# Q on 64 columns, later W0, index and w2 rows, R gathers in a row, and the product for P behind the first quarter of N13

### Which function is being tuned?

```
x = x + einsum('bct,bcd->bdt', x, W0[subjects]) + bias[subjects][:, :, None]
x = x + x @ W_base.T + scaling[e] * (((x @ Wt.T) @ A1[e].T) @ B_w[e].T) @ Wp.T      # e of 4, rank 16
x = x + einsum('bct,bcd->bdt', x, W2[conditions])
x = x + x @ W3.T + scalings[a] * ((x @ A3[a].T) @ Bm[a].T)                          # a of 8, rank 16
```

### What does the change do?

It acts on the prologue and on the first two pairs. The product for Q writes 64 columns, and VectorE makes the two copies of them as it leaves PSUM. The loads of adapters and W0 are issued by ScalarE once the second half of wpt has landed; bmt is loaded behind wt; only x of pair 0 is loaded ahead of the R table and w2. The gather of w2 rows waits for a1t rather than w3t. On TensorE the first quarter of N13 comes ahead of the product for P, and the product of qat with pick_e stands inside the column sums. VectorE corrects n3 ahead of the row numbers, scales q3 behind the copy of QN, and has another order in pairs 0 and 1, as ScalarE has. GpSimd issues the four first gathers of R ahead of chunks 2 and 3.

```diff
@@ -237,9 +237,9 @@
             sp.dma_start(a3t_sb, a3t).then_inc(loaded["a3t"], 16)
             sp.dma_start(wbase_sb[:], wbase).then_inc(loaded["wbase"], 16)
             sp.dma_start(n3_sb[:], w3t).then_inc(loaded["w3t"], 16)
-            sp.dma_start(q3_sb, bmt).then_inc(loaded["bmt"], 16)
             sp.dma_start(a1t_sb, a1t).then_inc(loaded["a1t"], 16)
             sp.dma_start(wt_sb, wt).then_inc(loaded["wt"], 16)
+            sp.dma_start(q3_sb, bmt).then_inc(loaded["bmt"], 16)
 
             def fetch_x(t, j):
                 sp.dma_start(x_f[j][:, :, :].rearrange("p k n -> p (k n)"),
@@ -262,8 +262,7 @@
                 sp.dma_start(r_table[RANKS * hl:RANKS * hl + E1 * RK, :], qn_part.bitcast(f32)).then_inc(table_stored, 16)
                 sp.dma_start(r_table[RANKS * hl + E1 * RK:RANKS * hl + RANKS, :], q3_part.bitcast(f32)).then_inc(table_stored, 16)
 
-            for j in range(GP):
-                fetch_x(j, j)
+            fetch_x(0, 0)
             store_r_table(0, r_hi_ready, qn_hi, q3_hi)
             store_r_table(1, r_lo_ready, qn_lo, q3_lo)
             sp.wait_ge(w2_plus_i, 1)
@@ -271,6 +270,8 @@
             sp.wait_ge(w2_first_stored, 16)
             for h in range(2):
                 fetch_w2(h, h)
+            for j in range(1, GP):
+                fetch_x(j, j)
             for t in range(GP, GP + 2):
                 sp.wait_ge(x_ready, t - GP + 1)
                 fetch_x(t, t - GP)
@@ -329,10 +330,8 @@
                 pe.wait_ge(wpt_loaded[half], 16)
                 for m in range(KT):
                     for k in range(KT // 2 * half, KT // 2 * (half + 1)):
-                        last = nc.tensor.matmul(
-                            bank[m][:, 0:128], wpt_sb[:, k, cols(m)],
-                            bwt_sb[:, k, :].rearrange("p (o n) -> p o n", o=1).to_broadcast([128, 2, E1 * RK]),
-                            start=(k == 0), stop=(k == KT - 1))
+                        last = nc.tensor.matmul(bank[m][:, 0:E1 * RK], wpt_sb[:, k, cols(m)], bwt_sb[:, k, :],
+                                                start=(k == 0), stop=(k == KT - 1))
                     if half:
                         last.then_inc(q_done, 1)
 
@@ -350,16 +349,16 @@
                 pe.wait_ge(n3_ready, k + 1)
                 last = nc.tensor.matmul(bank[7][:, :], both_q(k), n3_sb[:, k, :], start=(k == 0), stop=(k == KT - 1))
             last.then_inc(qn_done, 1)
+
+            def n13_product(m):
+                need(pe, u_f_ready, m)
+                accumulate(bank[m][:, :], lambda k: wbase_sb[:, k, cols(m)], lambda k: n3_sb[:, k, :]).then_inc(n13_done, 1)
+
+            pe.wait_ge(n1_ready, 1)
+            n13_product(0)
             pe.wait_ge(loaded["a1t"], 16)
             pe.wait_ge(loaded["wt"], 16)
             accumulate(bank[6][:, :], lambda k: a1t_sb[:, k, :], lambda k: wt_sb[:, k, :]).then_inc(pt_done, 1)
-
-            def n13_product(m):
-                need(pe, u_f_ready, m)
-                accumulate(bank[m][:, :], lambda k: wbase_sb[:, k, cols(m)], lambda k: n3_sb[:, k, :]).then_inc(n13_done, 1)
-
-            pe.wait_ge(n1_ready, 1)
-            n13_product(0)
             pe.wait_ge(pt_ready, 1)
             pe.wait_ge(qat_ready, 1)
             pe.wait_ge(ident_r_ready, 1)
@@ -426,6 +425,7 @@
                     pe.wait_ge(n13_ready, k + 1)
                     for part in range(2):
                         nc.tensor.matmul(bank[7][:, :], ones_r[:, :], n13[:, k, part, :], start=(k == 0 and part == 0), stop=False)
+                picked_coupling()
                 nc.tensor.matmul(bank[7][:, :], pick_e[0:64, :], qn_sb[0:64, :], start=False, stop=False)
                 pe.wait_ge(pick_a_ready, 1)
                 nc.tensor.matmul(bank[7][:, :], pick_a[:, :], q3_sb, start=False, stop=True).then_inc(sum_done, 1)
@@ -447,7 +447,6 @@
                             nc.tensor.matmul(g_ps[even][:, :], x_hl[j][:, k, xp, :], n13[:, k, np_, :],
                                              start=(k == 0 and xp == 0 and np_ == 0), stop=False)
                     if isinstance(h, int) and t == 0:
-                        picked_coupling()
                         channel_products(0, 0, 1)
                     need(pe, r_loaded[parity * GP + j], 16 * group_use(h, parity))
                     need(pe, z_ready, t + 1)
@@ -475,9 +474,6 @@
         @block.scalar
         def _(act):
             act.dma_start(subj_i[:, :], subjects).then_inc(loaded["subjects"], 16)
-            for copy in range(2):
-                act.dma_start(w0_f[64 * copy:64 * copy + 64, :, :], w0t).then_inc(loaded["w0"], 16)
-            act.dma_start(adapters_sb[:, :, :], adapters.to_broadcast([128, 2, B])).then_inc(loaded["adapters"], 16)
 
             def load_subjects(h, j):
                 return nc.values_load_multi_w_load_instructions(
@@ -535,6 +531,10 @@
 
             act.wait_ge(ones_ready, 1)
             nc.scalar.copy(ones_r[:, :], ones[:, :]).then_inc(ones_r_ready, 1)
+            act.wait_ge(wpt_loaded[1], 16)
+            act.dma_start(adapters_sb[:, :, :], adapters.to_broadcast([128, 2, B])).then_inc(loaded["adapters"], 16)
+            for copy in range(2):
+                act.dma_start(w0_f[64 * copy:64 * copy + 64, :, :], w0t).then_inc(loaded["w0"], 16)
             act.wait_ge(loaded["subjects"], 16)
             first_subjects = [load_subjects(0, j) for j in range(GP)]
             second_subjects = [load_subjects(1, j) for j in range(GP)]
@@ -597,22 +597,25 @@
                     even = j % 2
                     if not isinstance(h, int) or t >= 1:
                         g_high(t - 1, 1 - even)
-                    z_high(t, even)
+                    if not isinstance(h, int) or t != 1:
+                        z_high(t, even)
                     if j < GP - 1 or before_end(h, 1):
                         z_swap(t + 1, 1 - even)
                     if j < 1 or before_end(h, 1):
                         x_high(t + 3, (j + 3) % GP, h + 1 if j < 1 else h + 2)
+                    if isinstance(h, int) and t == 0:
+                        w2_high(1, 1)
                     if j < 2 or before_end(h, 1):
                         gather_u(load_combos(t + 2), t + 2, even)
+                    if isinstance(h, int) and t == 0:
+                        z_high(1, 1)
+                        l_high(0, 0)
+                        act.wait_ge(sum_done, 1)
+                        nc.scalar.copy(sum_f, bank[7][:, :]).then_inc(sum_ready, 1)
                     if before_end(h, 2):
                         if j == 0:
                             need(act, l_done, 2 * (h + 1))
                         pair_w0(load_subjects(h + 2, j), parity, j)
-                    if isinstance(h, int) and t == 0:
-                        w2_high(1, 1)
-                        l_high(0, 0)
-                        act.wait_ge(sum_done, 1)
-                        nc.scalar.copy(sum_f, bank[7][:, :]).then_inc(sum_ready, 1)
                     if j == 2 and before_end(h, 1):
                         l_high(h + 1, 1 - parity)
                     if j == 3 and before_end(h, 2):
@@ -655,7 +658,7 @@
                 dve.wait_ge(q_done, m + 1)
                 nc.vector.tensor_tensor(
                     q_sb[:, m, :, :].rearrange("p c (e r) -> p c e r", e=E1),
-                    bank[m][:, 0:128].rearrange("p (c e r) -> p c e r", e=E1, r=RK),
+                    bank[m][:, 0:E1 * RK].rearrange("p (o e r) -> p o e r", o=1, e=E1).to_broadcast([128, 2, E1, RK]),
                     scale1_sb[:, :].rearrange("p (o e i) -> p o e i", o=1, i=1).to_broadcast([128, 2, E1, RK]), ALU.mult
                 ).then_inc(q_ready, 1)
 
@@ -671,6 +674,10 @@
             dve.wait_ge(loaded["adapters"], 16)
             nc.vector.scalar_tensor_tensor(combo_sb[:, :], adapters_sb[0:1, 1, :], float(E1), adapters_sb[0:1, 0, :],
                                            ALU.mult, ALU.add).then_inc(combo_ready, 1)
+            dve.wait_ge(loaded["w3t"], 16)
+            for k in range(KT):
+                diag = slice(128 * k, 128 * k + 128)
+                nc.vector.tensor_tensor(n3_sb[:, k, diag], n3_sb[:, k, diag], ident[:, :], ALU.add).then_inc(n3_ready, 1)
             a_by_pair = adapters_sb[:, 1, :].rearrange("p (q b) -> p q b", b=2)
             e_by_pair = adapters_sb[:, 0, :].rearrange("p (q b) -> p q b", b=2)
             for hl in range(2):
@@ -678,10 +685,6 @@
                     rows = slice(64 * hl + RB * b, 64 * hl + RB * b + RB)
                     nc.vector.tensor_scalar(r_of_a[rows, :], a_by_pair[rows, :, b], r_row[rows, 1:2], r_row[rows, 0:1],
                                             ALU.mult, ALU.add).then_inc(r_row_ready, 1)
-            dve.wait_ge(loaded["w3t"], 16)
-            for k in range(KT):
-                diag = slice(128 * k, 128 * k + 128)
-                nc.vector.tensor_tensor(n3_sb[:, k, diag], n3_sb[:, k, diag], ident[:, :], ALU.add).then_inc(n3_ready, 1)
```

(52 more changed lines are left out.)

### What did one profiled run look like?

How to read it: one execution, slowest core, us unless ns; L and a number is a source line. 1 busy time by engine, 2 the same in 40 slices (tenths; PEclk the granted TensorE clock), 3 DMA queues, 4 the chain that set the end, 5 groups by cost and what they waited for, 6 DMA issues and landing times.

```text
span 344.3 us, 7616 instructions
## 1 busy us (share of the span) xinstructions
PE 335.5 (97%) x1587; PEld 269.8 (78%) x1587; DVE 253.5 (74%) x501; ACT 229.7 (67%) x636; POOL 188.0 (55%) x284
## 2 busy tenths in 40 slices
PE   7899998999999999999999999999999999999995
PEld 7845556878888888888888888888888888888884
DVE  2689989977777777777777777676777777777644
ACT  1149746767777777777686867676767777766640
POOL 1207898746656565655555556565455645565420
PEclk9999999999999999999999999999999999999999
DMA  7996692999889878888998797979898889886532
GB/s 190 413 406 165 147 323 79 245 312 296 240 255 240 251 241 253 254 242 229 248 250 255 232 263 233 255 238 251 241 241 268 224 252 243 240 246 200 182 124 93
DMA packets 53523, 82.30 MB, mean 239 GB/s; under 512 B 22513, under 2 KB 23026, under 8 KB 52866
## 3 DMA queue, kind: packets, MB, share of 16 engines
q1 hardware_dynamic: 47904, 62.81, 62.2%
q0 software_dynamic: 5296, 18.91, 17.9%
q10 hardware_dynamic: 306, 0.39, 0.5%
HBM read 62.16 MB, written 19.92 MB: 238 GB/s over the span
## 4 chain that ended last, share of the span: by engine, by line
PE 81%; DVE 7%; DMA 7%; issue 1%; SPq 1%; ACT 1%; ACTq 1%; POOL 0%; DVEq 0%; POOLq 0%
PE bank L447 50%; PE bank L398 12%; PE bank L317 8%; PE bank L455 4%; PE bank L454 4%; DMA n_sb<-w3t 3%; DMA w_rows<-w,small_sb 3%; PE bank L380 2%; DVE u_table L627 2%; DVE x_hl L627 1%; DVE n L627 1%; DVE w_b L627 1%; DVE s_sb L732 1%; DVE l_hl L627 0%; DVE l_sb L756 0%
## 5 line engine op out<-in xcount | busy, mean ns | idle before, releaser
L447 PE MATMUL bank<-n,x_hl 128*128 128x512 f32 x768 | 189.6, 396 | 0.0
L447 PEld LDWEIGHTS bank<-n,x_hl 128*128 128x128 f32 x768 | 140.2, 189 | 28.5
L949 POOL TENSOR_TENSOR zs<-zw 128x128 f32<-128x128 f32 x64 | 45.0, 703 | 106.9 <-DVE zw L773 106.8
L783 DVE SCALAR_TENSOR_TENSOR out_sb<-s_sb,beta_cols,bank 128x512 f32<-128x512 f32 x63 | 46.9, 747 | 59.4 <-issue 41.6
L926 POOL DMA_INDIRECT r_sb<-r_table,r_at x64 | 66.9, 1046 | 9.8 <-issue 2.6
L398 PE MATMUL bank<-g_hl,l_hl 128*128 128x512 f32 x189 | 53.7, 393 | 0.0
L627 DVE TENSOR_TENSOR x_hl<-x_f,x_hl 128x512 fp32r<-128x512 f32 x64 | 51.1, 798 | 2.0 <-ACT x_hl L516 0.8
L499 ACT CAST w_b<-w_table 128x64 fp32r x128 | 24.4, 243 | 41.5 <-issue 41.5
L529 ACT CAST g_hl<-bank 128x512 fp32r<-128x512 f32 x64 | 37.2, 582 | 17.3 <-PE bank L455 17.0
L493 ACT CAST u_sb<-u_table 128x256 fp32r x128 | 45.4, 403 | 2.0 <-issue 1.7
L627 DVE TENSOR_TENSOR g_hl<-bank,g_hl 128x512 fp32r<-128x512 f32 (+1 forms) x65 | 43.8, 676 | 2.4 <-ACT g_hl L529 2.3
(11 more groups left out here) (119 smaller groups left out, 299.2 us busy)
## 6 DMA issues: line engine op xcount, KB each, us to landing
x_f<-xt SPq DMA_DIRECT2D x64, 256.0 KB, 3.7
s_sb<-sum_batch SPq DMA_DIRECT2D x128, 128.0 KB, 3.8
out<-out_sb SPq DMA_DIRECT2D x63, 256.0 KB, 4.5
w_f<-w_batch SPq DMA_DIRECT2D x32, 128.0 KB
w_batch<-w_rows SPq DMA_DIRECT2D x1, 1792.0 KB, 8.5
u_table<-wpt SPq DMA_DIRECT2D x2, 512.0 KB, 6.1
wbase_sb<-wbase SPq DMA_DIRECT2D x1, 1024.0 KB, 9.1
n_sb<-w3t SPq DMA_DIRECT2D x1, 1024.0 KB, 11.5
```

The lines of the kernel that those rows point to most:

```text
L447: nc.tensor.matmul(g_ps[even][:, :], x_hl[j][:, k, xp, :], n13[:, k, np_, :], start=(k == 0 and xp == 0 and np_ == 0), stop=False)
L783: nc.vector.scalar_tensor_tensor(out_sb[slot], s_sb[slot][:, :], beta_cols[:, bass.ds(t, 1)], out_ps[even][:, :], ALU.mult, ALU.add).then_ ...
L949: nc.gpsimd.tensor_tensor(zs[even][:, :], zw[even][:, 0:128], zw[even][:, 128:256], ALU.add).then_inc(zs_ready, 1)
```

### What were the times without the change?

| | before |
|---|---|
| median of the runs | 345.75 us |
| the profiled execution's own time | 346.24 us |
| its span | 344.3 us |
| TensorE busy | 335.5 us (97%) |
| VectorE busy | 253.5 us (74%) |
| ScalarE busy | 229.7 us (67%) |
| GpSimd busy | 188.0 us (55%) |
| TensorE busy from 40 to 50 us, 50 to 60 us | 9.54 us, 8.80 us |
| TensorE busy from 100 to 320 us | 220.00 us |

### What did the forecast say?

TensorE was taken to bound the kernel where the change acts; -0.4 + 1.4 + 0.5 - 1.5 = 0.0 us, leaning a little below, gave 345.6 us, 8 times in 10 between 344.2 and 347.2 us.

### What happened to the run time?

The kernel now needs 1.4% more time.

With the change the kernel takes 351.13 us (median of five executions) against 345.63 us before on the same chip (345.4 to 345.78 us). Four of the five lie between 350.5 and 351.93 us; the fifth, 356.34 us, is in a slow state and does not enter the ratio. The ratio is 1.0142, with a 95% interval from 1.0122 to 1.0163: about 4.9 us slower. The profiled execution took 350.50 us with a span of 348.3 us, 4.0 us longer than before.

What follows compares the result with a forecast made beforehand.

Steps and rivals of the forecast that it cites:

- TensorE bounds the kernel, and a shift of its loop reaches the end undiminished: TensorE has work back to back from wbase's landing at 12.84 us; a shift of the loop's start reaches the end.
- The work starts 0.4 us earlier, by lighter traffic ahead of wbase and an earlier correction of n3: At the start of TensorE's work: less traffic ahead of wbase and n3 corrected sooner save some 0.4 us, an estimate.
- Putting the first quarter of N13 ahead of the product for P opens a gap of 1.4 us on TensorE: After P, now last: ScalarE's rounding, VectorE's subtraction and hand-overs leave about 1.4 us open on TensorE.
- Everything behind P comes later, 0.5 us for it and for x of pair 1 (x1) landing behind w2: R table, w2 rows, p_hl and u_table come later and x1 lands behind w2: 0.5 us added.
- Four gathers of R in a row free VectorE of GpSimd's tensor work: During the u_table subtractions: VectorE is free of GpSimd's tensor work, which roughly keeps that chain in step.
- 1.5 us given back in the first pairs: Pairs 0 and 1: z_lo moved ahead, group 1 evacuated earlier, pick of E off the path; 1.5 us at most.
- The strongest other way: At the column sums: TensorE waits some 1.5 us for pick_a, giving about 347.1 us; slower by over 0.2%: chance 0.30.

### Why was the prediction wrong?

The prediction was 345.6 us, no change that can be seen; 351.13 us was measured, outside the range of 344.2 to 347.2 us.

**The main cause** is that x of pair 1 came too late, by a chain that two parts of the change form together. The product for P (a low-rank part of the folded weights), moved behind the first quarter of N13 (the folded 512x512 matrix), holds back the low part of the R table; the w2 rows are stored and loaded behind it, and x of pair 1, now fetched behind w2, was issued at 37.51 us and landed at 44.01 us. ScalarE, in its own order, rounds it ahead of the copies that the very first z product (z = U x, of pair 0) needs, so TensorE stood idle for 3.94 us, and then ran for some 3 us at half clock. With the fetch of x alone put back the ratio to the kernel before fell from 1.0142 to 1.0038, the wait to 0.93 us; with the product for P alone put back it fell to 1.0046; with both put back it was 0.9975. So either part costs 0.6% to 0.7% without the other and both 1.7%; that the two together cost more than their sum is seen in the wait of the profiled executions (3.94 us, against 0.93 and 2.06 us), not clear of noise in the times.

Step by step:

- *TensorE bounds the kernel, and a shift of its loop reaches the end undiminished.* Right. TensorE was busy for 220.00 us of the 220 us from 100 to 320 us in both kernels, and the shift did reach the end: the g product of pair 2 starts 3.96 us later, the span is 4.0 us longer.
- *The work starts 0.4 us earlier, by lighter traffic ahead of wbase and an earlier correction of n3.* Right in kind, mis-sized: the product for QN, the first that needs n3, starts 2.01 us earlier. The wpt halves landed a median of 4.7 us after their issue instead of 6.1 us, the small table 5.1 us instead of 7.4 us, and wbase 7.2 us instead of 9.1 us, now that ScalarE's transfers of W0 and the adapters start later; no run changed that order alone. But 1.12 us of it was lost at once: the adapters' indices now landed at 13.94 us, VectorE waited 1.27 us for them, and everything in its list behind them, the correction of wbase too, held up the first quarter of N13. The prediction did not see this wait.
- *Putting the first quarter of N13 ahead of the product for P opens a gap of 1.4 us on TensorE.* Right: 1.41 us was measured. A further 0.46 us opened ahead of the second quarter of N13, which waits for VectorE to empty its bank. With the 1.12 us of the step above, and some tenths by which the ends of matmuls are modelled to overlap, from the product for QN to the end of N13 it took 3.55 us more.
- *Everything behind P comes later, 0.5 us for it and for x of pair 1 (x1) landing behind w2.* This is the step that failed. The delay of the w2 rows was named; what was wrong is its price, 3.97 us plus the half clock instead of 0.5 us. The landing of x1 would have had to be put at its issue plus what the queue then holds. In this kernel it lies behind four loads of w2 in the same queue, which move short rows, and beside four gathers of R that now run in a row: 6.5 us from issue to landing. In the kernel before with only the x fetch late it was 4.0 us, with the gathers spread; in the changed kernel with P alone put back, 5.2 us, with the gathers in a row. So the gathers can be part of it, but no run moved them alone. Some of the wait is the w2 rows' own: with x early 0.93 us of it stayed. The median of all x fetches in the loop, 3.7 us, is no guide to a transfer in a full queue.
- *Half clock.* Not foreseen. After 3.94 us of idle time the granted clock fell to 0.50 from about 46.2 to 49.6 us, and from the first z product to z times R it took 7.23 us, against 5.60 us where the wait was 0.93 us: 1.6 us. With 3.5 us of extra products laid into the wait the clock stayed at 1.00. Over whole executions the mean granted clock says the same: 0.990 to 0.995 in all five of the changed kernel, 0.998 or more in all eight with the extra products and in all ten with x early. The Trainium skill, in "TensorE: Matmul & The Clock Gate", section "HAM oscillation — how this bites in real kernels", says that a wait for a DMA can make the array fall back to half its clock for the work behind the wait; this trace agrees.
- *Four gathers of R in a row free VectorE of GpSimd's tensor work.* Right: the four u_table subtractions took 2.54 us instead of 5.81 us; in the kernel before with only x late, where chunks of GpSimd's multiply_add stand between the gathers, they took 5.81 us again. The Trainium skill, in "SBUF — State Buffer", section "SBUF: two separate sides", says that VectorE and GpSimd take turns at a shared pair of ports, VectorE when it reads two operands from SBUF; the trace agrees. But the chain ended with ScalarE's wait for x1, where a faster VectorE is worth nothing: behind u_table and x of pair 0 VectorE itself was idle for 3.43 us waiting for the w2 rows and 1.78 us waiting for x1.
- *1.5 us given back in the first pairs.* Mis-sized, to the kernel's favour: both waits of TensorE for z_lo (the low part of z) in pairs 0 and 1, 0.46 and 0.74 us before, went, and with x early, where no half clock blurs it, from the first z product to the g product of pair 2 it took 58.62 - 43.01 = 15.61 us instead of 58.71 - 39.89 = 18.82 us, 3.2 us less.
- *The strongest other way, TensorE waiting some 1.5 us for pick_a, the last operand of the column sums.* Did not happen: there was no idle time ahead of its product at 56.31 us. A slower end was foreseen, but by a path that was not the one taken.

The sum as predicted was -0.4 + 1.4 + 0.5 - 1.5 = 0.0 us. By the spans it is -2.01 + 3.55 + 3.97 + 1.6 (half clock) - 3.2 (first pairs) = +3.9 us. The two gains and the cost of the exchange were taken too small, and the 0.5 us for x1 and all else behind P eight times too small. The total of the runs, 4.9 us, is larger than the 4.0 us of the profiled spans; the profiled execution was the quickest of its kernel, and that of the kernel before, at 346.24 us, was above its median of 345.75 us.

### What carries over to other kernels?

When a load is moved behind another, find the first instruction that reads it in the list of its engine, and then everything that stands behind that instruction: an engine that works in order makes all of it wait, whether it needs the data or not. Price the landing from the moment of issue, which is the end of the chain ahead of it in the issuing engine, plus what the queue holds, and not by a median of the steady loop. Two moves that each look harmless have to be followed down one common chain: here each cost 0.6% to 0.7%, and 1.7% together. And a late transfer is priced against the work that hides it: the same late fetch cost 0.17%, within noise, in the kernel before, where VectorE was busy until 39.0 us, and 0.71% where the rest of the change let the work ahead of it end sooner.

### What did the runs show of the hardware?

- After an idle time of 3.94 us TensorE's granted clock fell to 0.50 some 0.8 us into the next work, and stayed low for 3.4 us; after idle times of 2.06 us and 0.93 us in two other profiled executions it stayed at 1.00 behind the wait. The wait costs more than its length.
- In one execution with Q on 64 columns the records of Q took 422 ns each (7.06 us) where that of the changed kernel took 276 ns (3.76 us), and the product behind it 2.04 us instead of 1.13 us, while the granted clock was printed as 1.00. The warm-up products ahead of them take about 429 ns each in the kernel before as well. So work can run at the slow pace of the beginning without a lower granted clock in the rows; a wait of 0.56 us for wpt stood ahead of it, but one of 0.62 us stood there in the kernel before, whose records of Q took 281 ns. What decides it stays open.
- Q on 64 columns is hardly quicker than on 128: 276 ns against 278 ns for a record. Halving the columns of so small a product saved nothing on TensorE itself.
- The kernels with parts of the change spread more: 344.9 to 349.9 us with P put back and x late, against 345.3 to 347.3 us for the kernel before on the same chip, and 343.1 to 347.3 us with x early too, against 345.0 to 347.3 us. With P put back and x late the slower executions mostly show a lower mean granted clock (seven of ten at 0.990 to 0.995); with x early it is 0.997 or more in all, and what differs there was not traced.
